# Scores of two heads by one matmul against a zero-padded receptance factor

**Profile.** One profiled execution on the slowest core, in us unless ns is written; L12 is line 12 of the kernel. 1 busy time (PEld: TensorE's weight loads), 2 busy tenths in 40 slices (PEclk: granted clock), 3 DMA queues, 4 the chain that ended last, 5 costly groups with the idle time before them and its releaser, 6 DMA issues.

```text
span 951.5 us, 18408 instructions; the slowest of 8 cores (943.8 to 951.5 us)
## 1 busy us (share of the span) xinstructions
PE 883.5 (93%) x6280; PEld 468.4 (49%) x6280; DVE 445.1 (47%) x868; ACT 367.1 (39%) x595; POOL 266.9 (28%) x309
## 2 busy tenths in 40 slices
PE   2688389999999999999889999999999999999996
PEld 1246146666666666665544444444444444444442
DVE  5330278888888888867674245200322003210123
ACT  0236137475757565665643311144012420044111
POOL 2164423333333333322220016210234003420041
PEclk9999679999999999999979999999999999999999
DMA  8999744555455554447978982130012201210011
GB/s 234 323 310 247 251 156 145 178 179 166 153 171 178 170 148 144 152 146 244 253 257 252 318 270 89 45 89 1 23 67 85 49 1 45 89 44 1 1 66 45
DMA packets 56535, 137.61 MB, mean 145 GB/s; under 512 B 21978, under 2 KB 22106, under 8 KB 55292
## 3 DMA queue, kind: packets, MB, share of 16 engines
q1 hardware_dynamic: 56380, 136.29, 46.0%
q0 software_dynamic: 64, 0.13, 0.1%
HBM read 102.98 MB, written 33.69 MB: 144 GB/s over the span
## 4 chain that ended last, share of the span: by engine, by line
PE 73%; DVE 9%; DMA 9%; issue 5%; POOL 1%; ACT 1%; SPq 1%; DVEq 0%; POOLq 0%; ACTq 0%
PE pb L715 23%; PE up L681 15%; PE op L681 7%; PE pb L547 7%; PE pb L518 6%; PE pb L532 6%; DMA wsp<-Wo 3%; DVE xn_fm L780 3%; PE up L559 2%; DMA wsp<-Wk 2%; DMA wsp<-Wr 1%; DMA wsp<-Wv 1%; DMA wsd<-Ww 1%; DVE bn L860 1%; DVE ktil L810 1%
## 5 line engine op out<-in xcount | busy, mean ns | idle before, releaser
L715 PE MATMUL pb<-fw,fh 128*128 128x512 bf16 x1024 | 221.7, 379 | 0.0
L715 PEld LDWEIGHTS pb<-fw,fh 128*128 128x128 bf16 x1024 | 100.2, 98 | 120.8
L681 PE MATMUL up<-fxn,fw 128*128 128x512 bf16 x664 | 150.5, 379 | 0.0
L958 DVE SCALAR_TENSOR_TENSOR ft<-pb,ft 128x512 f32<-128x512 f32 x32 | 22.1, 690 | 235.1 <-PE pb L715 231.0
L681 PEld LDWEIGHTS up<-fxn,fw 128*128 128x128 bf16 x664 | 64.9, 98 | 78.1
L1100 ACT ACTIVATE fh<-up,b1col 128x512 bf16<-128x512 f32 x83 | 57.0, 687 | 102.0 <-PE up L681 102.0
L1116 ACT ACTIVATE fo<-ft,rs 128x1024 f32<-128x1024 f32 (+1 forms) x17 | 20.1, 1187 | 181.5 <-POOL rs L1229 181.5
L681 PE MATMUL op<-fxn,fw 128*128 128x512 bf16 x328 | 77.5, 379 | 0.0
L1046 ACT ACTIVATE Eb<-up 128x454 bf16<-128x454 f32 x128 | 63.0, 546 | 37.3 <-PE up L559 37.3
L1219 POOL TENSOR_SCALAR rs<-mv 128x1 f32<-128x1 f32 x16 | 3.9, 245 | 238.6 <-DVE mv L968 238.5
L886 DVE SCALAR_TENSOR_TENSOR dqw<-dqi,sc 128x1024 bf16<-128x1024 int32 x48 | 58.3, 1217 | 10.2 <-DMA dqi<-q 10.2
(11 more groups left out here) (107 smaller groups left out, 1185.3 us busy)
## 6 DMA issues: line engine op xcount, KB each, us to landing
dqi<-q SPq DMA_DIRECT2D x58, 512.0 KB, 5.7
w_d<-dqw SPq DMA_DIRECT2D x48, 256.0 KB, 3.0
xb<-x SPq DMA_DIRECT2D x16, 512.0 KB, 3.8
xr<-x SPq DMA_DIRECT2D x16, 512.0 KB, 4.7
u_d<-xr SPq DMA_DIRECT2D x16, 512.0 KB, 6.3
fw<-w_d SPq DMA_DIRECT2D x4, 2048.0 KB, 12.5
fu<-u_d SPq DMA_DIRECT2D x16, 512.0 KB, 4.1
out<-fo SPq DMA_DIRECT2D x15, 512.0 KB, 2.9
```

Source lines behind the costliest of these rows:

```text
L681: ins = e.matmul(bank, fw1[:, c0:c0 + 128], fx[:, 512 * k:512 * (k + 1)], start=(k == 0), stop=(k == KSL - 1), skip_group_check=True)
L715: ins = e.matmul(pb[i % 4], fh[:, 512 * k + 128 * j:512 * k + 128 * (j + 1)], fw2[:, D * k + 512 * hf:D * k + 512 * (hf + 1)], start=(k == ...
L958: e.scalar_tensor_tensor(out=tl, in0=pb[i % 4], scalar=0.5, op0=ALU.mult, in1=tl, op1=ALU.add).then_inc(s_t, 1)
```

**Old kernel.**

| what | before |
|---|---|
| time, median of 3 runs | 952.94 us (952.63 to 953.74) |
| time of the profiled execution | 953.08 us |
| its span, slowest core | 951.5 us |
| TensorE matmuls busy | 883.5 us, 93% |
| VectorE busy | 445.1 us, 47% |
| ScalarE busy | 367.1 us, 39% |
| GpSimd busy | 266.9 us, 28% |
| masked scores `pev` on VectorE, one | 1218 ns |
| product `rt0` on GpSimd, one | 1044 ns |

**Task.**

```python
# attention half, per head (hs = 64, 16 heads); H = D // HS
w = sigmoid(xn @ Wx @ Ww + bw); k = xn @ Wk; v = xn @ Wv; r = sigmoid(xn @ Wr)
def step(state, inp):
    kt, vt, wt, rt = inp
    state = (1.0 - wt)[..., None] * state + kt[..., None] * vt[..., None, :]
    out = jnp.einsum('bhd,bhde->bhe', rt, state)
    return (state, out)
y = outs @ Wo
# the layer
x = x + layernorm(attention(layernorm(x)))
x = x + layernorm(residual + 0.5 * (silu(layernorm(x) @ w1 + b1) @ w2 + b2))   # w1, w2 dequantized from int32
```

**Modification.** The two heads of a slice, on partitions 0 to 63 and 64 to 127, get their scores by one matmul that contracts over all 128 partitions. The moving operand `rtz` has two planes of 128 columns per slice: plane u holds head u's factor on its 64 partitions and zeros on the other 64. `rtz` is zeroed once, and then only the non-zero halves are written, each by an operation on 64 partitions; GpSimd's product for `rt0` is split in the same way. A score block is 16 matmuls with 64 moving columns instead of 32 with 32. The order of heads in `up` and `pev` changes with it. Counts on the semaphores follow. Small tiles are packed more tightly for room, and the row of ones is taken from the first row of the mask. Core of the diff:

```diff
-    rs2 = [sb(f"rs2{i}", [128, 1], F32) for i in range(2)]
-    nm3 = [sb(f"nm3{i}", [128, 1], F32) for i in range(2)]
+    rsnm = sb("rsnm", [128, 4], F32)
+    rs2 = [rsnm[:, i:i + 1] for i in range(2)]
+    nm3 = [rsnm[:, i + 2:i + 3] for i in range(2)]
...
-    bwrow = sb("bwrow", [128, D + 128], BF16)
-    ones = bwrow[0:1, D:D + 128]
+    bwrow = sb("bwrow", [128, D], BF16)
+    ones = msk[0:1, :]
...
-    rtil = sb("rtil", [128, KSL, 128], BF16)
...
+    rtz = sb("rtz", [128, KSL, 2, 128], BF16)
...
     def tensor_P(e, c, hh):
...
             for q in range(4):
                 sl = 4 * hh + q
-                for u in range(2):
-                    ins = e.matmul(up[0:sr, 512 * u + 128 * q + 32 * i:512 * u + 128 * q + 32 * i + 32],
-                                   ktil[64 * u:64 * u + 64, sl, KT_OFF[i]:KT_OFF[i] + sr],
-                                   rtil[64 * u:64 * u + 64, sl, 32 * i:32 * i + 32],
-                                   start=True, stop=True, skip_group_check=True)
+                ins = e.matmul(up[0:sr, 256 * q:256 * (q + 1)].rearrange("p (u t) -> p u t", u=2)
+                               [:, :, 32 * i:32 * i + 32],
+                               ktil[:, sl, KT_OFF[i]:KT_OFF[i] + sr],
+                               rtz[:, sl, :, 32 * i:32 * i + 32],
+                               start=True, stop=True, skip_group_check=True)
...
     def tensor_PV(e, c, hh):
...
-                               pev[hh][:, 512 * u + 128 * q:512 * u + 128 * (q + 1)],
+                               pev[hh][:, 256 * q + 128 * u:256 * q + 128 * (u + 1)],
...
     def vector_prog(e):
-        e.memset(ones, 1.0).then_inc(s_init, 1)
         e.memset(nhalf[:, :], -0.5).then_inc(s_init, 1)
         e.memset(S[0][:, :], 0.0).then_inc(s_init, 1)
+        e.memset(rtz[:, :, :, :].rearrange("q s u t -> q (s u t)"), 0.0).then_inc(s_init, 1)
...
     def vector_kt(e, c, hh):
...
-        e.tensor_mul(out=rtil[:, a:b, :], in0=rfm[p % 2][:, a:b, t0:t0 + 128],
-                     in1=Ec[:, a:b, R_C:R_C + 128]).then_inc(s_rt, 1)
+        for u in range(2):
+            r = slice(64 * u, 64 * u + 64)
+            e.tensor_mul(out=rtz[r, a:b, u, :], in0=rfm[p % 2][r, a:b, t0:t0 + 128],
+                         in1=Ec[r, a:b, R_C:R_C + 128]).then_inc(s_rt, 1)
...
     def gpsimd_r0(e, c, hh):
         a, b = 4 * hh, 4 * hh + 4
-        e.wait_ge(s_rt, 2 * c + hh + 1)
+        e.wait_ge(s_rt, 2 * (2 * c + hh + 1))
         if c:
             e.wait_ge(s_PV, 2 * c - 1 + hh)
-        e.tensor_tensor(out=rt0[:, a:b, :].rearrange("q s (i t) -> q s i t", t=32),
-                        in0=rtil[:, a:b, :].rearrange("q s (i t) -> q s i t", t=32),
-                        in1=Eb[c % 2][:, a:b, ES_C:ES_C + 4].unsqueeze(3).broadcast_to(
-                            [128, 4, 4, 32]), op=ALU.mult).then_inc(s_r0, 1)
+        for u in range(2):
+            r = slice(64 * u, 64 * u + 64)
+            if u:
+                e.wait_ge(s_r0, 4 * c + 2 * hh + 1)
+            e.tensor_tensor(out=rt0[r, a:b, :].rearrange("q s (i t) -> q s i t", t=32),
+                            in0=rtz[r, a:b, u, :].rearrange("q s (i t) -> q s i t", t=32),
+                            in1=Eb[c % 2][r, a:b, ES_C:ES_C + 4].unsqueeze(3).broadcast_to(
+                                [64, 4, 4, 32]), op=ALU.mult).then_inc(s_r0, 1)
+        e.wait_ge(s_r0, 4 * c + 2 * hh + 2)
```

More of the change, by code:

```diff
@@ L33 @@
 NE = 454
-EST = 456
+EST = 454
 def build_constants():
@@ L415, in sync_ffn @@
         e.wait_ge(s_kt, 8 * NCH)
-        e.wait_ge(s_rt, 2 * NCH)
+        e.wait_ge(s_rt, 4 * NCH)
         for t in range(2):
@@ L572, in tensor_P @@
                 sl = 4 * hh + q
-                for u in range(2):
-                    ins = e.matmul(up[0:sr, 512 * u + 128 * q + 32 * i:512 * u + 128 * q + 32 * i + 32],
-                                   ktil[64 * u:64 * u + 64, sl, KT_OFF[i]:KT_OFF[i] + sr],
-                                   rtil[64 * u:64 * u + 64, sl, 32 * i:32 * i + 32],
-                                   start=True, stop=True, skip_group_check=True)
+                ins = e.matmul(up[0:sr, 256 * q:256 * (q + 1)].rearrange("p (u t) -> p u t", u=2)
[3 more added lines that the diff above has]
+                               start=True, stop=True, skip_group_check=True)
         ins.then_inc(s_P, 1)
     def tensor_PV(e, c, hh):
-        e.wait_ge(s_r0, 2 * c + hh + 1)
+        e.wait_ge(s_r0, 2 * (2 * c + hh + 1))
         if c or hh:
@@ L807, in vector_kt @@
                 e.wait_ge(s_tk, c)
-                e.wait_ge(s_r0, 2 * c)
+                e.wait_ge(s_r0, 4 * c)
         for i in range(NSUB):
@@ L1034, in scalar_block @@
             if p >= 2:
-                e.wait_ge(s_rt, 2 * 2 * (p - 1))
+                e.wait_ge(s_rt, 4 * 2 * (p - 1))
             e.activation(out=rfm[p % 2][:, 2 * m:2 * m + 2, :].rearrange("q s t -> q (s t)"),
@@ L1043, in scalar_E @@
             e.wait_ge(s_kt, 8 * (c - 1))
-            e.wait_ge(s_rt, 2 * (c - 1))
-            e.wait_ge(s_r0, 2 * (c - 1))
+            e.wait_ge(s_rt, 4 * (c - 1))
+            e.wait_ge(s_r0, 4 * (c - 1))
         e.activation(out=Eb[c % 2][:, sl, 0:NE],
@@ L1096, in scalar_ffn @@
                     e.wait_ge(s_PV, 2 * NCH)
-                    e.wait_ge(s_r0, 2 * NCH)
+                    e.wait_ge(s_r0, 4 * NCH)
                 if n == NF + 7 and g == 0:
```

**Forecast.** The prediction took VectorE to bound the attention slots up to the transposes. 952.9 + 4.4 (eleven slots) + 1.6 (last four) - 1 (first and last blocks) gave 958 us, shaded to 957.5; 8 in 10 between 950.5 and 962.

**Outcome.** The kernel now needs 1.1% more time.

The kernel after takes 963.62 us (median of 4 runs, 963.51 to 964.25) against 953.34 us for the kernel before in the same session: a ratio of 1.0109, interval 1.0092 to 1.0127, so 10.3 us slower. The profiled execution's slowest core spans 962.0 us.

The account below looks back on a forecast made before the run.

Parts of the forecast that it names:

- the path: In attention slots VectorE sets the time up to the last xn_fm; TensorE's saved time only lengthens its 0.23 us wait.
- the 0.28 us: Before pev in each slot: its wait for scores absorbs part of VectorE's added 0.68 us; about 0.40 us reaches the transposes.
- VectorE's term: VectorE's rtil product becomes two, each assumed 0.42 us with 0.34 us showing as delay: 0.68 us more per slot before pev.
- the shorter score block: TensorE's score blocks: 16 full matmuls in some 0.6 us against 0.88 us, up to 0.3 us saved per block.
- The last slots: Last four slots, without xn_fm but led by VectorE's chain: about 0.4 us more each, +1.6 us.
- The 1 us: The first and last blocks give back about 1 us of the added time.
- Its doubled work: GpSimd in the slots: its doubled products fit into its idle time.

**Why the prediction was right in direction and wrong in size.**

The forecast was 957.5 us, 4.6 us more than before; the measured loss is 10.3 us, outside the range that ended at 962 us.

**The main cause.** VectorE's product for the receptance factor became two, on partitions 0 to 63 and 64 to 127, and VectorE's chain in each slot decides when the transposes on TensorE may start. With that product alone put back to one operation, and the wide matmuls and all else of the change kept, the kernel took 950.71 us against 951.84 us, 0.9989 (0.9979 to 0.9999) of the time before, where the full change took 1.0109: the whole loss lies there.

**Right: the path.** It was argued that VectorE leads each slot up to the last `xn_fm`, so that its added time is paid and TensorE's saved time only lengthens a wait. The trace after shows it. From VectorE's last read of a projection to the next transposes a slot takes 14.28 us in place of 13.51 us, and in the rest of the slot, where TensorE leads, 11.63 us in both. Before the change TensorE's scores still came last ahead of the masked scores `pev`, by the 0.28 us that the forecast had set against VectorE's added time; after it VectorE leads the whole stretch. The wait of the transposes for `xn_fm` went from 0.23 to 0.73 us in a slot, and with half the columns in the matmuls, a score block 0.06 us shorter, to 0.80 us. The mean slot went from 25.19 to 25.95 us.

**Wrong: the size of VectorE's term.** The step that failed is the assumption that a half product costs 0.42 us, "of which 0.34 us shows as delay of the next instruction", and with it the "0.68 us more per slot". A half product does cost 0.42 us, but the overlap with the neighbours, which the 0.34 us counted on, is lost. The pair takes 0.90 us to the start of the next instruction, 0.56 us more than the one product, 1.12 us more per slot. The wait of `pev` for scores absorbed 0.36 us of it (the step from `spb` to `pev` went from 0.96 to 0.60 us), more than the 0.28 us that had been set off, which leaves 0.76 us per slot, as measured, where 0.40 us had been forecast. From slot 1 to slot 11 that is 7.6 us, against 4.4 us.

**What stood behind it.** With two products over all 128 partitions the pair took 0.68 us, a slot 25.56 us, 0.37 us more than before, and the kernel 1.0055 (1.0040 to 1.0070) of the time before, 5.1 us more: close to the 4.6 us forecast for the change. The lost overlap is therefore the missing half. With both halves on partitions 0 to 63 the pair took 0.67 us too, and the stretch of a slot that VectorE leads took 13.79 us, as with full products (13.81 us); the time as a whole, 1.0088 (1.0064 to 1.0112), does not decide it, and TensorE there also waits 3.8 us for ScalarE, against 1.4 us with full products, for a reason that no run tests. So the overlap is lost where an instruction starts at another partition than the one in front of it, which happens twice per pair: at the second half, and at the next full instruction.

**Wrong, but without effect: the shorter score block.** Sixteen wide matmuls were to take 0.6 us; they take 0.94 us, no less than the 32 narrow ones (0.88 us). The pace taken from the columns, some 27 ns for 64, was nearly right: in half of the block the measured step is 29 ns. Two things were left out. The narrow matmuls already ran two at a time, one on each row half, 25 ns a pair where the wide one takes 29 ns. And in the other half of the block the steps do not go by the columns: with 96 weight columns they are 45 ns in both kernels, and the first step into the sub-blocks with 64 and with 96 weight columns is 0.12 to 0.13 us (0.10 to 0.11 us with the narrow matmuls); why is not shown. So the change let the group behind a block start 0.03 us earlier, but completed the scores 0.06 us later. With VectorE's product put back to one operation the wide matmuls therefore gained nothing: a slot took 25.21 us, before the change 25.19 us.

**The rest.** The last slots, 11 to 15, cost 2.1 us, not 1.6 us. The 1 us that the first and last blocks were to give back did not come: the matmuls had nothing to give, and from slot 15 to the end the kernel after takes 0.6 us more. Where in that part the 0.6 us arise is not shown.

**Right: GpSimd.** Its doubled work is free: with one product on GpSimd in place of two the ratio stayed at 1.0110, though GpSimd's busy time fell by 35 us.

**What to carry to other kernels.**

Before TensorE's work is repacked, look at which engine ends last at the point where the slot closes; here it was VectorE, and what was added there was paid but for 0.36 of 1.12 us, while TensorE had nothing to gain. Splitting an elementwise operation by partitions halves no cost: each part took the time of the whole (0.42 us), and each change of the starting partition also takes away the overlap with the neighbour, so keep such operations on one range or put equal ranges next to each other. Count small matmuls by the starts of single ones in the trace, not by their number and not by a mean over the block: here two on separate row halves started 3 to 4 ns apart, and a quarter of a block's time went into two steps between sub-blocks.

**What the runs showed of the hardware.**

- VectorE: behind a product of 128x512 or 64x512 bf16 an instruction that has nothing to wait for and starts at the same partition starts about 0.08 us before the product ends (0.42 us long, it lets the next start after 0.34 us). After a change from partition 0 to 64, or back, it starts 0.44 to 0.46 us after the start of a product of 0.42 us, so without overlap. The Trainium skill, page "VectorE: DVE Perf Modes", section "Two Vector instructions with no wait between them", states this rule: an instruction whose input or output starts in another group of 32 partitions than that of the last access to the same memory is held until all earlier ones have finished. The traces agree: 0.90 us per pair with the change of range, 0.68 and 0.67 us without.
- TensorE: two matmuls of 64 rows and 32 columns on separate row halves start 3 to 4 ns apart, and such pairs follow at 25 ns with 32 or 128 weight columns. Matmuls of 128 rows, each with its own weight load, follow at 29 ns with 64 columns and at 25 ns with 32. With 96 weight columns the step is 45 ns in all three kernels, and the first step into the sub-blocks with 64 and with 96 weight columns is 0.10 to 0.13 us. The Trainium skill, page "TensorE: Matmul & The Clock Gate", section "Back-to-back issue gap", gives a floor of about 25 ns up to 64 columns. The pairs and the full-height matmuls with 32 columns agree with it; with 64 columns it was 29 ns here. The means over a block, 49 and 45 ns, are higher only for the longer steps.
- GpSimd: a half product takes no less than a full one (1045 ns in the kernel with one product on VectorE, against 1044 ns for the full one before), and 1258 ns in the kernel after, whose halves fall beside other instructions of VectorE. With a full product on GpSimd beside VectorE's halves it took 1455 ns. No run here isolates what stretches it.
